# A graph kernel: norms and table stages cut into five pieces, a wait moved to the sync engine, constants made a stage earlier

**Profiler page.** How to read it: one execution, slowest core, us unless ns; L and a number is a source line. 1 busy time by engine, 2 the same in 40 slices (tenths; PEclk the granted TensorE clock), 3 DMA queues, 4 the chain that set the end, 5 groups by cost and what they waited for, 6 DMA issues and landing times. The chain is left out here.

```text
span 8069.3 us, 161882 instructions
## 1 busy us (share of the span) xinstructions
PE 5626.1 (70%) x45916; PEld 4600.7 (57%) x45917; DVE 5014.8 (62%) x12633; ACT 3093.1 (38%) x7593; POOL 3914.1 (49%) x3719
## 2 busy tenths in 40 slices
PE   2222236555547787869999965999995788898477
PEld 2222214554446686747777754777774577777377
DVE  8444445766557686645555546788876688887611
ACT  1111101455537585634444432333333233333300
POOL 2777751556540000047777714666663566666200
PEclk9999998766669898989999987999997899999788
DMA  4111132222224242335555542444445344444355
GB/s 175 52 53 52 53 113 89 70 82 90 88 71 148 99 161 101 107 101 147 145 145 146 139 50 83 118 118 118 120 117 61 101 121 117 121 119 118 39 205 212
DMA packets 663064, 880.67 MB, mean 109 GB/s; under 512 B 304972, under 2 KB 487547, under 8 KB 643961
## 3 DMA queue, kind: packets, MB, share of 16 engines
q1 hardware_dynamic: 553320, 674.25, 25.8%
q0 software_dynamic: 109568, 204.13, 12.5%
HBM read 645.04 MB, written 232.98 MB: 109 GB/s over the span
## 5 line engine op out<-in xcount | busy, mean ns | idle before, releaser
L986 POOL DMA_INDIRECT rows<-source_table_heads,idxb x1760 | 1686.3, 958 | 1140.5 <-issue 480.4
L986 POOL DMA_INDIRECT rows<-source_table,idxb x880 | 882.0, 1002 | 1435.0 <-ACT idxb L1006 1114.1
L1775 DVE TENSOR_REDUCE gtop<-ps_top 128x2 f32<-128x1024 f32 x880 | 1036.9, 1220 | 176.4 <-PE ps_top L1888 172.4
L783 PE MATMUL ps_cells<-hot 128*128 128x128 bf16 x4608 | 550.6, 271 | 494.8 <-issue 280.6
L361 POOL DMA_INDIRECT records<-recb,idxb x784 | 763.2, 973 | 256.0 <-issue 247.1
L783 PEld LDWEIGHTS ps_cells<-hot 128*128 128x128 bf16 x4608 | 429.7, 124 | 543.0 <-issue 537.0
L1853 PE MATMUL ps_e<-ident,rows 128*128 128x128 f32 x3520 | 538.1, 299 | 227.3 <-issue 114.8
L389 PE MATMUL ps_g<-hott 64*128 64x128 bf16 x784 | 101.0, 307 | 719.4 <-ACT hott L405 715.3
L1853 PEld LDWEIGHTS ps_e<-ident,rows 128*128 128x128 f32 x3520 | 460.1, 204 | 234.3 <-issue 119.1
L1092 PE MATMUL ps_acc<-rows,pt 128*128 128x131 f32 x3750 | 528.1, 282 | 81.9 <-ACT pt L1139 79.5
L726 POOL TENSOR_SCALAR none<-logs 128x640 f32<-128x640 f32 x125 | 328.2, 2626 | 489.9 <-ACT logs L804 488.7
(11 more groups left out here) (331 smaller groups left out, 13505.8 us busy)
## 6 DMA issues: line engine op xcount, KB each, us to landing
logs<-log_counts SPq DMA_DIRECT2D x75, 1600.0 KB
hot<-target_rows SPq DMA_DIRECT2D x440, 256.0 KB, 2.8
wt<-edge_weights SPq DMA_DIRECT2D x50, 1600.0 KB
target_rows<-hot SPq DMA_DIRECT2D x220, 256.0 KB
hott<-target_columns SPq DMA_DIRECT2D x440, 128.0 KB
edge_weights<-both SPq DMA_DIRECT2D x125, 320.0 KB
log_counts<-none SPq DMA_DIRECT2D x125, 320.0 KB, 2.2
records<-blank SPq DMA_DIRECT2D x16, 1870.0 KB
```

Source lines behind the costliest of these rows:

```text
L783: pe.matmul(tile[:, 0:P], hot[k][:, 0, j // 2, :, j % 2], hot[k][:, m, j // 2, :, j % 2], start=False, stop=m == 4, skip_group_check=True)
L986: g.indirect_dma_start(out=rows[r][:, k, :], out_offset=None, in_=table, in_offset=bass.IndirectOffsetOnAxis(ap=idxb[r][:, k:k + 1], axis= ...
L1775: ve.tensor_reduce(gtop[:, 2 * half:2 * half + 2], ps_top[:, 2 * half:2 * half + 2, :], AX.X, ALU.max) \
```

**Old kernel.**

- median of three runs: 8087.32 us (8083.19 to 8091.83)
- profiled execution: 8071.05 us, span 8069.3 us
- PE busy (TensorE products): 5626.1 us, 70%
- DVE busy (VectorE): 5014.8 us, 62%
- POOL busy (GpSimd): 3914.1 us, 49%
- ACT busy (ScalarE): 3093.1 us, 38%
- stretch of the dense build: about 1311 to 2388 us of the span
- granted TensorE clock, mean of the span: 0.892

**Task.**

```python
h = relu(layernorm(x));  x = x + gat(h)      # 3 layers: product, edge softmax, sum, batch norm over nodes
h = relu(layernorm(x));  x = x + mpnn(h)     # edge MLP, sum by target, two linear layers, layernorm * gamma + beta
h = relu(layernorm(x));  x = x + gatv2(h)    # 2 layers: product + bias, edge softmax by 4 heads,
                                             # layernorm * g + b, elu
h = relu(layernorm(x));  x = x + gcn(h)      # 2 layers: product, weighted sum, layernorm * g + be, relu
```

**Modification.**

- `normalise`: the 25 blocks are taken as five pieces of five. ScalarE normalises two pieces of five in the plain form, or three with scale and shift; VectorE does the others. The steps behind go piece by piece, and some are folded into one instruction.
- `linear`: the store of the table goes in five parts, the cutting into bf16 parts is done by ScalarE and VectorE while products run, and GpSimd clears the accumulators meanwhile.
- `gat_norm`: made and used by pieces.
- `dense_tiles`: PE no longer fetches `until`; SyncE does, waits for `cleared`, and passes `granted` on. The stores that SyncE issued are issued by ScalarE and GpSimd. The constants are made in `spread_pairs`.
- `count_cells`: `SEG` is 49 instead of 7, so each running sum goes over 784 columns at once, at the end.

```diff
 HT = 16
-SEG = 7
+SEG = ET // HT
 EF = 64
...
+PIECE = 5
...
+                    g.memset(c.band[:, :, :, :], 0.0).then_inc(cleared, 1)
+                    g.iota(c.iotan[:, :, :], [[1, P], [0, 2]], base=0, channel_multiplier=0,
+                           allow_small_or_imprecise_dtypes=True)
+                    g.memset(c.zero[:, :], 0.0)
+                    g.memset(c.tiny[:, :], float(2 ** -100))
+                    g.wait_ge(cleared, 1)
+                    g.affine_select(out=c.band[:, NB, 1, :], in_=c.band[:, NB, 1, :], compare_op=ALU.not_equal, fill=1.0,
+                                    base=0, pattern=[[-1, P]], channel_multiplier=1)
...
-                    g.iota(iotan[:, :, :], [[1, P], [0, 2]], base=0, channel_multiplier=0,
-                           allow_small_or_imprecise_dtypes=True).then_inc(consts, 1)
-                    g.memset(band[:, :, :, :], 0.0).then_inc(consts, 1)
-                    g.memset(zero[:, :], 0.0).then_inc(consts, 1)
-                    g.memset(tiny[:, :], float(2 ** -100)).then_inc(consts, 1)
-                    g.wait_ge(consts, 4)
-                    g.affine_select(out=band[:, NB, 1, :], in_=band[:, NB, 1, :], compare_op=ALU.not_equal, fill=1.0,
-                                    base=0, pattern=[[-1, P]], channel_multiplier=1).then_inc(consts, 1)
...
                             g.wait_ge(marked, b * (CELLS // RUN) + (r + 1))
                             g.sem_inc(begun, 1)
                             g.tensor_tensor(none[r][:, :, :], none[r][:, :, :], logs[r][:, :, :], ALU.add).then_inc(masked[r], 1)
+                            g.wait_ge(masked[r], b + 1)
+                            g.sem_inc(begun, 1)
+                            g.dma_start(rows_l[:, bass.ds(b, 1), r, :].rearrange("p o f -> p (o f)"),
+                                        none[r][:, :, :].rearrange("p q f -> p (q f)")).then_inc(logs_out[r], 16)
...
                     with pe.Fori(0, BATCHES // 2) as i:
-                        _, turn = nc.values_load_multi_w_load_instructions(
-                            c.turn[0:1, bass.ds(i * (2 * PB), 2 * PB)], engines=[pe.engine], min_val=0, max_val=RUN - 1,
-                            skip_runtime_bounds_check_because="a cell's number modulo RUN")
-                        _, until = nc.values_load_multi_w_load_instructions(
-                            c.until[0:1, bass.ds(i * (PB // 2), PB // 2)], engines=[pe.engine], min_val=1, max_val=NB * CELLS)
                         for k in range(2):
                             n = 2 * i + k
+                            _, turn = nc.values_load_multi_w_load_instructions(
+                                c.turn[0:1, bass.ds(n * PB, PB)], engines=[pe.engine], min_val=0, max_val=RUN - 1,
+                                skip_runtime_bounds_check_because="a cell's number modulo RUN")
                             pe.wait_ge(hot_ready, n + 1)
                             pe.sem_inc(begun, 1)
                             for j in range(PB):
                                 if j % 4 == 0:
-                                    pe.wait_ge(cleared, until[(k * PB + j) // 4])
-                                tile = ps[:, bass.ds(turn[k * PB + j], 1), :].rearrange("p a f -> p (a f)")
+                                    pe.wait_ge(granted, n * (PB // 4) + (j // 4 + 1))
+                                    pe.sem_inc(begun, 1)
+                                tile = ps[:, bass.ds(turn[j], 1), :].rearrange("p a f -> p (a f)")
                                 for m in range(2, 5):
                                     pe.matmul(tile[:, 0:P], hot[k][:, 0, j // 2, :, j % 2], hot[k][:, m, j // 2, :, j % 2], start=False, stop=m == 4,
...
                         def log(r):
+                            act.dma_start(rows_w[:, bass.ds(b, 1), r, :].rearrange("p o (q f) -> p (o q) f", f=P),
+                                          both[r][:, :, 0, :]).then_inc(sums_out[r], 16)
                             act.activation(logs[r][:, :, :], both[r][:, :, 1, :], ACT.Ln, bias=tiny[:, 0:1]).then_inc(logged[r], 1)
...
-                    with sp.Fori(0, NB) as b:
-                        for r in range(CELLS // RUN):
-                            sp.wait_ge(copied, b * CELLS + (r + 1) * RUN)
-                            sp.dma_start(rows_w[:, bass.ds(b, 1), r, :].rearrange("p o (q f) -> p (o q) f", f=P),
-                                         both[r][:, :, 0, :]).then_inc(sums_out[r], 16)
-                            sp.wait_ge(masked[r], b + 1)
-                            sp.dma_start(rows_l[:, bass.ds(b, 1), r, :].rearrange("p o f -> p (o f)"),
-                                         none[r][:, :, :].rearrange("p q f -> p (q f)")).then_inc(logs_out[r], 16)
+                    with sp.Fori(0, BATCHES) as n:
+                        _, until = nc.values_load_multi_w_load_instructions(
+                            c.until[0:1, bass.ds(n * (PB // 4), PB // 4)], engines=[sp.engine], min_val=1, max_val=NB * CELLS)
+                        for j in range(PB // 4):
+                            sp.wait_ge(cleared, until[j])
+                            sp.sem_inc(granted, 1)
...
+        plain = scale is None
+        by_act = (0, 1) if plain else (0, 2, 4)
+        order = (2, 3, 4) if plain else (1, 0, 3, 2, 4)
+        part = pieces()
...
-                    for b in range(NB):
-                        ins = act.activation(target[:, b, :], x[:, b, :], fn, bias=shiftm[:, b:b + 1],
-                                             scale=rstd[:, b:b + 1])
-                    ins.then_inc(normed, 1)
+                    for q in by_act:
+                        for b in range(q * PIECE, (q + 1) * PIECE):
+                            ins = act.activation((out if plain else tmp)[:, b, :], x[:, b, :], ACT.Relu if plain and relu else ACT.Identity,
+                                                 bias=shiftm[:, b:b + 1], scale=rstd[:, b:b + 1])
+                        ins.then_inc(normed, 1)
                     if elu:
-                        act.wait_ge(pre, 1)
-                        act.activation(tmp2[:, :, :], tmp2[:, :, :], ACT.Exp).then_inc(exped, 1)
+                        for k, q in enumerate(order):
+                            act.wait_ge(pre, k + 1)
+                            act.activation(tmp2[:, part[q], :], tmp2[:, part[q], :], ACT.Exp).then_inc(exped, 1)
...
-                    step(ins)
-                    ve.memset(eps[:, :], EPS).then_inc(var_ready, 1)
+                    ins.then_inc(var_ready, 1)
...
-                    ve.wait_ge(normed, 1)
+                    ve.wait_ge(coef_ready, 1)
+                    def scaled(q):
+                        if plain:
+                            for b in range(q * PIECE, (q + 1) * PIECE):
+                                ins = ve.tensor_scalar(tmp[:, b, :], x[:, b, :], rstd[:, b:b + 1], shiftm[:, b:b + 1], ALU.mult, ALU.add)
+                            step(ins)
+                        elif q in by_act:
+                            ve.wait_ge(normed, by_act.index(q) + 1)
+                            for k, op in enumerate((ALU.mult, ALU.add)):
+                                step(ve.tensor_tensor(tmp[:, part[q], :], tmp[:, part[q], :],
+                                                      rows[:, k:k + 1, :].to_broadcast([BN, PIECE, D]), op))
+                        else:
+                            for b in range(q * PIECE, (q + 1) * PIECE):
+                                ins = ve.scalar_tensor_tensor(tmp[:, b, :], x[:, b, :], mv[:, b, 0:1], rows[:, 0, :], ALU.subtract, ALU.mult)
+                            step(ins)
+                            for b in range(q * PIECE, (q + 1) * PIECE):
+                                ins = ve.scalar_tensor_tensor(tmp[:, b, :], tmp[:, b, :], rstd[:, b:b + 1], rows[:, 1, :], ALU.mult, ALU.add)
+                            step(ins)
+                    def bent(k):
+                        at = part[order[k]]
+                        ve.wait_ge(exped, k + 1)
+                        to = out if add_to is None else tmp2
+                        ins = ve.scalar_tensor_tensor(to[:, at, :], tmp2[:, at, :], -1.0, tmp[:, at, :], ALU.add, ALU.max)
+                        if add_to is not None:
+                            step(ins)
+                            ve.tensor_tensor(add_to[:, at, :], add_to[:, at, :], tmp2[:, at, :], ALU.add)
                     if not plain:
                         ve.wait_ge(rows_in, 32)
-                        step(ve.tensor_tensor(tmp[:, :, :], tmp[:, :, :],
-                                              rows[:, 0:1, :].to_broadcast([BN, NB, D]), ALU.mult))
-                        step(ve.tensor_tensor(tmp[:, :, :], tmp[:, :, :],
-                                              rows[:, 1:2, :].to_broadcast([BN, NB, D]), ALU.add))
+                    for k, q in enumerate(order):
+                        scaled(q)
+                        at = part[q]
+                        if elu:
```

(160 more changed lines are left out.)

12 lines of the change are left out of this document (2 added, 10 removed).

**Forecast.** Stages run one behind the other, each closed by a barrier, so stage gains reach the end: 29 + 57 + 30 + 50 + 12 + 65 = 243 us saved, giving 7,845 us; range 7,775 to 7,950 us.

**Effect.** The kernel now needs 3.2% less time.

The changed kernel takes 7817.97 us (median of 8 runs, 7809.66 to 7822.44), the kernel before 8076.77 us (8 runs, 8066.66 to 8091.83). The ratio is 0.9676, with a 95% interval of 0.9665 to 0.9687: 259 us less. The forecast was 7,845 us, 243 us less than the 8,087 us of then.

What follows compares the result with a forecast made beforehand.

Steps and rivals of the forecast that it cites:

- the count: Counting stage: 175 scans of 0.41 us become 25 of 784 columns, costing by column; 12 us saved.
- 65 us with the constants: Dense build: net gain from PE's shorter fetch and the constants, against store issues on ScalarE and grants over SyncE; 65 us.
- the 56 us for PE's fetch: Dense build: PE idles 280.6 us for "issue", fetching 40 register values a turn; 32 remain, so about 56 us go.
- overlap: Dense build: with the fetch in two parts, shorter gaps overlap ScalarE's clears, which PE waits 209 us for; no separate size.
- The stores' issue on ScalarE: Dense build: ScalarE issues 125 stores, 0.38 us each on SyncE; a cost up to 48 us, partly hidden.
- The way to slower: Dense build: store issues and SyncE hop add 2.3 us per each of 125 groups, over 290 us; 8,130 us; slower 0.03.
- The constants' 14.5 us go under spreading: Head of the dense build: making the constants during spreading hides their 14.5 us; counted within the dense build's net 65.
- 29 plain and 57 with scale: Layer norms: sharing between engines and folding steps saves 29 us over four plain norms, 57 over five with scale and shift.
- the 12 us for ScalarE's 25 normalising calls of 0.479 us: Layer norms: these calls hold everything for 12 us; shared between engines about 4.8 us, 7 saved per plain norm.
- the new work on VectorE: Norms with scale and shift: normalising, scaling and shifting, shared between engines, fall from 19 to about 9 us.
- The batch norms: Three batch norms: PE waits 25.7 us for z; both passes now overlap their producer, about 10 us each, 30 saved.
- the table stages: Three table stages: cutting and storing during the product removes waits for store and barrier, cuts and clear; 50 us saved.

**Why the prediction was right, and where its terms were not.**

The forecast was 7,845 us, 243 us less, in a range of 7,775 to 7,950 us; 7,818 us were measured, 259 us less, at a ratio of 0.9676 (0.9665 to 0.9687). Its reasoning, that the stages stand one behind the other so that a stage's gain reaches the end whole, holds: with the change of the dense build alone the kernel took 0.9875 of before, with a dense build of 946.8 us against 947.1 in the full change, and by the traces the stages that it named gained 267 us, while all the rest lost 7. Three of its terms were well off, one too small and two too large. That the sum still came within 16 us is luck: these errors cancelled. The dense build, its stores and the constants were tested alone; the gains of the norms, table stages and the count are read from the distances between starts in the two traces.

The main cause of the outcome is the dense build: 109.8 of 260 us of the span. What did it is that PE no longer fetches and checks the counts that it waits for. Putting that fetch back on PE, with its values unused, made the changed kernel 139 us slower by the ratios (dense build 947.1 to 1083.7 us). The forecast gave the dense build 65 us with the constants, 51 without. The term that was mis-sized is the 56 us for PE's fetch, taken as 8 of 40 register values and so a fifth of the 280.6 us of "issue": it priced the values alike. The eight that left cost 0.59 us to fetch and 0.28 us each for a range check that the other 32 don't have, 2.9 us of a gap of 5.97 us, which is 139 us over 48 turns and not 56. Part of that can come back: with the stores moved already, handing the eight values to SyncE shortened the gaps at a new turn by 129 us and lengthened PE's other gaps by 33, so that the dense build lost 97 us. The cut of the fetch in two took 29.5 us more; the forecast named it as overlap and put no number on it.

The stores' issue on ScalarE was forecast to cost something under 48 us. Moved alone, the stores made the kernel 16 us slower (ratio 1.0020, 1.0010 to 1.0029). The sign and the size hold. The way to slower, that the issues and the hop over SyncE cost 2.3 us for each of 125 groups of cells (288 us, where the forecast wrote over 290), did not come: PE's gaps inside batches grew by 17 us in all.

"The constants' 14.5 us go under spreading" was wrong. From the end of counting to the first hot tile the gain was 0.5 us. With the constants put back at the head of the dense build the kernel took 0.9681 of before (0.9663 to 0.9700), and the stretch from VectorE's first pick to the first hot tile was 60.6 us, beside 60.1 us with them moved and 61.1 us before. GpSimd's clear of `band`, 11.19 us, started 0.09 us ahead of that first pick (a VectorE instruction of the spreading stage), and this pick took 11.38 us, where most take 0.48. The forecast took GpSimd's queue to be free there, which it was, and did not ask what the clear would hold up on VectorE. The Trainium skill, "SBUF — State Buffer", in the section on the two separate sides of SBUF, says that VectorE in a two-port mode and GpSimd take one shared pair of ports as an exclusive lock, for the whole instruction of whichever starts first; this trace agrees, with a pick that ends 0.28 us after the clear, but no run shows the pick's mode.

The norms gained 58 us where 86 were forecast (29 plain and 57 with scale). The plain ones gained about 18 of the 29, the others about 40 of the 57. The mis-sized term is the 12 us for ScalarE's 25 normalising calls of 0.479 us: the mean of one is its length, and the next begins 0.39 us after it, so they take 9.7 us. VectorE's wait for them in the trace of before, 48.9 us for five norms, said 9.8 us each. So normalising, scaling and shifting took 16.8 us before, where the forecast had 19. And the new work on VectorE was under-priced: these steps still take it 10.6 us, where the forecast had about 9. Two pieces of the five go by calls over 128 columns (0.34 us each, the next beginning after 0.26 us), and three by two passes over 640 columns at 0.82 us, at which five would take 4.1 us where one pass over 3200 columns takes 3.5.

The rest came out near. The batch norms gained 26.8 us (30 forecast), the table stages 56.0 us (50), and the count 16.0 us (12): 25 scans of 1.76 us took 42.2 us busy where 175 took 59.4. Against the forecast the dense build paid 59 us more, tables and count together 10 more, norms, constants and batch norms together 45 less, and 7 us were lost over all the rest: 17 us by the spans, and 16 by the medians.

**What to carry to other kernels.**

Before pricing a loop's "issue" time by the number of values fetched, list the instructions on that queue: by its durations a checked value on PE cost five times an unchecked one here (0.35 against 0.07 us), and it can be fetched and waited for by an idle engine that only passes a count on. Whether leaving out the checks on PE would have won as much wasn't tried. Nor was a change of the fetch on ScalarE, the engine that PE still waits for: five checked values hold its queue for 2.25 us per group of five cells, 281 us in all, before and after. Take the length of a series from the wait that it caused or from its first start to its last end, not from the mean of one times the count. Work moved to an idle engine has to be set against what the engine beside it does in those microseconds: here a clear of 11 us on GpSimd held a VectorE instruction of 0.48 us for as long.

**What the runs showed of the hardware.**

- Fetching values into registers took 0.30 us for four on SyncE, 0.59 us for eight, 1.11 us for sixteen and 2.13 us for thirty-two on PE: 67 to 75 ns for each. On ScalarE five took 1.12 us in the median (0.55 to 2.27), 224 ns for each. The Trainium skill, "Runtime: NRT & Kernel Launch", in its section on instruction fetch, gives about 200 ns per register for loads from HBM; with a source in on-chip memory, PE's and SyncE's rows here show a third of that, and ScalarE's about as much.
- Two savings in PE's fetch did not add. Fetching once per batch in place of once per two batches took 65 us off the dense build with the eight checked values on PE and 29.5 us without them. The gaps inside batches, where PE waits for ScalarE's clears, fell by 46 us in the first case and by 9 in the second; why isn't shown.
- GpSimd's 11.19 us clear ran at its own length while VectorE's pick stood, in the changed kernel; at the head of the dense build, alone, it took the same 11.19 us. Only VectorE was slowed. GpSimd's next two instructions, of 1.53 and 0.79 us, held the next two picks likewise (1.55 and 0.82 us).
